# Attention scores of a tile as two 64 by 56 products on separate halves of the array's columns

**Profiler page.** The page is one execution under the profiler, slowest core; times in us unless marked ns, Lnnn a source line. Parts: engine busy times, 40 slices in busy tenths (PEclk is TensorE's granted clock), DMA queues, the critical chain, the costliest instruction groups (busy, mean ns, idle before and its releaser), DMA issues. The chain is left out here.

```text
span 628.9 us, 9668 instructions
## 1 busy us (share of the span) xinstructions
PE 607.0 (97%) x3111; PEld 443.6 (71%) x3111; DVE 469.3 (75%) x853; ACT 275.4 (44%) x461; POOL 210.8 (34%) x172
## 2 busy tenths in 40 slices
PE   7998999999999999999999999999999999989996
PEld 4456677777777777778888796666666766658884
DVE  4886987777787778476655647778778779889985
ACT  2245444445544445454444232333323333476783
POOL 2210355533345543327644330000000000026995
PEclk9999999999999999989999999999999999999999
DMA  8931666566665554000410002354334435000001
GB/s 249 355 111 55 254 234 238 193 217 219 235 258 220 196 218 160 2 0 1 132 45 0 0 2 76 98 149 122 110 106 139 122 93 152 19 1 1 1 2 59
DMA packets 26265, 76.13 MB, mean 121 GB/s; under 512 B 7056, under 2 KB 7184, under 8 KB 26240
## 3 DMA queue, kind: packets, MB, share of 16 engines
q1 hardware_dynamic: 26240, 75.82, 36.1%
HBM read 74.79 MB, written 1.02 MB: 121 GB/s over the span
## 5 line engine op out<-in xcount | busy, mean ns | idle before, releaser
L469 POOL TENSOR_TENSOR rstd<-mv,half 112x1 f32<-112x1 f32 x32 | 17.6, 550 | 238.6 <-DVE mv L843 227.3
L1310 PE MATMUL acc<-zT,woring 128*128 128x448 f32 x240 | 95.6, 541 | 0.0
L1345 PE MATMUL bank<-xT,wring 128*128 128x384 f32 (+1 forms) x304 | 90.8, 441 | 0.6 <-ACT xT L623 0.6
L489 POOL TENSOR_TENSOR regB<-regB 128x1536 bf16<-128x1536 bf16 (+1 forms) x18 | 49.8, 2768 | 123.8 <-DVE regB L956 123.8
L1345 PEld LDWEIGHTS bank<-xT,wring 128*128 128x128 f32 x304 | 53.0, 190 | 34.5 <-issue 7.8
L1310 PEld LDWEIGHTS acc<-zT,woring 128*128 128x128 f32 x240 | 43.3, 190 | 33.4 <-issue 33.4
L1357 PE MATMUL bank<-wring,xT 128*128 128x128 f32 x512 | 60.5, 276 | 0.0
L907 DVE TENSOR_TENSOR smM<-bank,causal 128x448 f32<-128x448 f32 x32 | 20.0, 624 | 53.9 <-PE bank L1425 53.1
L1357 PEld LDWEIGHTS bank<-wring,xT 128*128 128x128 f32 x512 | 58.7, 192 | 0.0
L490 POOL TENSOR_TENSOR regA<-regB 128x1536 bf16 (+2 forms) x18 | 50.9, 2827 | 2.8 <-POOL regB L489 2.2
L676 ACT ACTIVATE sm<-sm 128x28 f32<-128x28 f32 x32 | 7.2, 226 | 95.5 <-DVE sm L914 95.5
(11 more groups left out here) (193 smaller groups left out, 1260.7 us busy)
## 6 DMA issues: line engine op xcount, KB each, us to landing
wring<-wqkv SPq DMA_DIRECT2D x16, 768.0 KB, 5.3
regB<-wf SPq DMA_DIRECT2D x16, 768.0 KB, 6.7
wg<-wg SPq DMA_DIRECT2D x16, 768.0 KB, 8.0
regB<-words SPq DMA_DIRECT2D x128, 66.0 KB, 2.2
woring<-wo SPq DMA_DIRECT2D x32, 256.0 KB, 2.7
wring<-wq SPq DMA_DIRECT2D x16, 384.0 KB, 3.3
krT<-scales SPq DMA_DIRECT2D x16, 192.0 KB, 3.3
regB<-scales SPq DMA_DIRECT2D x16, 192.0 KB, 3.2
```

The source lines that it names most:

```text
L489: link(nc.gpsimd.tensor_tensor(qr[:, cc], absw[s][:, cc], qd[:, cc], ALU.add))
L1310: last = mm(acc[o][:, 0:NT], woring[s][:, o * P:(o + 1) * P], zT[:], start=False, stop=at(j, HEADS - 2))
L1345: last = mm(packed(bq, tiles), w[:, k * P:(k + 1) * P], later((spread, dense)[n](xT[:, k, :], tiles)), start=(k == 0), stop=(k == KD - 1))
```

**Starting point.**

| | before |
|---|---|
| median of 3 runs | 631.39 us (628.47 to 632.03) |
| profiled execution | 630.65 us, span 628.9 us |
| TensorE matmul busy | 607.0 us (97%), 3111 matmuls |
| TensorE weight loads busy (overlapping) | 443.6 us (71%) |
| VectorE busy | 469.3 us (75%) |
| ScalarE busy | 275.4 us (44%) |
| GpSimd busy | 210.8 us (34%) |
| granted TensorE clock | 0.997 |

**Task.**

```python
# layer 0, 16 heads of 128
scores = jnp.einsum('biph,biqh->biqp', k, q)
masked = scores * mask - jnp.float32(10000000000.0) * (1.0 - mask)
attn = jax.nn.softmax(masked / jnp.sqrt(jnp.float32(d_head)), axis=-1)
z = jnp.einsum('biqp,biph->biqh', attn, v)
# layer 1, 16 heads of 128 + 64
scores = jnp.einsum('bhqd,bhkd->bhqk', q, k) * scaling
scores = jnp.where(causal[None, None], scores, NEG)
probs = jax.nn.softmax(scores.astype(jnp.float32), axis=-1)
out = jnp.einsum('bhqk,bhkd->bhqd', probs, v)
```

**Modification.** Clips do not cross the middle of a tile: the first 64 query slots belong to the first 56 tokens, the other 64 to the other 56. Each score product of 128 slots by 112 keys becomes two of 64 slots by 56 keys; the second writes partitions 64 to 127, hence uses the other half of the array's columns. A bank then holds 56 scores for each row and tile, not 112. The rotary products are split in the same way, on quarters of the array, and come behind the plain scores of their head instead of ahead. GpSimd builds a mask `near` of 56 columns once, and VectorE's mask product and sum take 4 x 56 elements for each row instead of 4 x 112.

```diff
--- before.py
+++ after.py
@@ -37,6 +37,8 @@
 GT, GP = TT // GROUPS, 32
 CPG = GT // SEQ
 LT = CPT * (SEQ - 1)
+BLOCKS = 2
+BT, BP = TT // BLOCKS, P // BLOCKS
 NL = TILES * LT
 IN, D = 1024, 512
 KI, KD = IN // P, D // P
@@ -216,6 +218,7 @@
         ident = sb("ident", [P, P], F32)
         clip = sb("clip", [P, TT], F32)
         causal = sb("causal", [P, TT], F32)
+        near = sb("near", [P, BT], F32)
         ones = sb("ones", [P, 2], F32)
         zeros = sb("zeros", [P, D], BF16)
         seen = sb("seen", [P, SEQ], F32)
@@ -227,7 +230,7 @@
         x_in = [sem(f"x_in{t}") for t in range(TILES)]
         tok_in = [sem(f"tok_in{c}") for c in range(4)]
         cols_in, rows_in, wkva_in = sem("cols_in"), sem("rows_in"), sem("wkva_in")
-        zeros_ready, const_ready = sem("zeros_ready"), sem("const_ready")
+        zeros_ready, const_ready, near_ready = sem("zeros_ready"), sem("const_ready"), sem("near_ready")
         zeroed, x_step_ready, lat_step_ready = sem("zeroed"), sem("x_step_ready"), sem("lat_step_ready")
 
         var_ready, rstd_ready, xhat_ready = sem("var_ready"), sem("rstd_ready"), sem("xhat_ready")
@@ -301,6 +304,18 @@
         def slots(t):
 
             return slice(t * P, (t + 1) * P)
+
+        def block_slots(h, t=0):
+
+            return slice(t * P + h * BP, t * P + (h + 1) * BP)
+
+        def block_keys(h, t=0):
+
+            return slice(t * TT + h * BT, t * TT + (h + 1) * BT)
+
+        def block_scores(t):
+
+            return slice(t * BT, (t + 1) * BT)
 
         def spread(x, tiles=slice(0, TILES)):
 
@@ -460,6 +475,10 @@
                                     pattern=[[-GP, GROUPS], [-SEQ, GT // SEQ], [-1, SEQ]],
                                     channel_multiplier=1).then_inc(const_ready, 1)
             pool.wait_ge(const_ready, 1)
+            for h in range(BLOCKS):
+                last = nc.gpsimd.tensor_copy(near[block_slots(h), :], causal[block_slots(h), block_keys(h)])
+            last.then_inc(near_ready, 1)
+            pool.wait_ge(near_ready, 1)
             roots = [0]
 
             def root(t):
@@ -900,13 +919,16 @@
             embedded(2)
             embedded(3)
 
+            dve.wait_ge(near_ready, 1)
+
             def softmax(n, j, s):
                 a = A[n]
                 dve.wait_ge(a["s_done"], j + 1)
 
-                link(nc.vector.tensor_tensor(smM[:], score_bank[n][s][:, 0:NT].rearrange("p (t c) -> p t c", t=TILES),
-                                             causal[:].unsqueeze(1).to_broadcast([P, TILES, TT]), ALU.mult))
-                link(nc.vector.tensor_reduce(sm[:, 0], smM[:].rearrange("p t (b j) -> p t j b", j=SEQ),
+                masked = smM[:, :, 0:BT]
+                link(nc.vector.tensor_tensor(masked, score_bank[n][s][:, 0:TILES * BT].rearrange("p (t c) -> p t c", t=TILES),
+                                             near[:].unsqueeze(1).to_broadcast([P, TILES, BT]), ALU.mult))
+                link(nc.vector.tensor_reduce(sm[:, 0], masked.rearrange("p t (b j) -> p t j b", j=SEQ),
                                              AX.X, ALU.add))
                 link(nc.vector.tensor_tensor(sm[:, 0], sm[:, 0],
                                              unseen[n][:].unsqueeze(1).to_broadcast([P, TILES, SEQ]), ALU.add))
@@ -1367,9 +1389,12 @@
             def rotary_scores():
 
                 for t in range(TILES):
-                    for i, rows_ in enumerate((slice(0, ROPE), slice(ROPE, P))):
-                        mm(score_bank[1][i][:, tok(t)], qrT[rows_, slots(t)], krT[rows_, i, tok(t)],
-                           start=(t == 0), stop=False)
+                    for h in range(BLOCKS):
+                        for i, rows_ in enumerate((slice(0, ROPE), slice(ROPE, P))):
+                            last = mm(score_bank[1][i][block_slots(h), block_scores(t)], qrT[rows_, block_slots(h, t)],
+                               krT[rows_, i, block_keys(h, t)], start=(i == 1 and t == 0),
+                               stop=(i == 0 and t == TILES - 1))
+                return last
 
             def head(n):
                 a = A[n]
@@ -1418,12 +1443,14 @@
                     if n == 1 or not first(j):
                         last.then_inc(a["v_done"], 1)
                     pe.wait_ge(a["k_used"], j + 1)
+                    for t in range(TILES):
+                        for h in range(BLOCKS):
+                            last = mm(score_bank[n][s][block_slots(h), block_scores(t)], qT[:, block_slots(h, t)],
+                                      kT[:, block_keys(h, t)], start=(n == 0 or (s == 0 and t == 0)),
+                                      stop=(n == 0 or (s == 1 and t == TILES - 1)))
                     if n == 1 and s == 0:
 
-                        rotary_scores()
-                    for t in range(TILES):
-                        last = mm(score_bank[n][s][:, tok(t)], qT[:, slots(t)], kT[:, tok(t)], start=(n == 0),
-                                  stop=(n == 0 or t == TILES - 1))
+                        last = rotary_scores()
                     last.then_inc(a["s_done"], 1)
                     if not first(j):
                         project(n, j - 1, ps, pu)
```

**After the run.** Change in run time: -1.6%.

| | before | after |
|---|---|---|
| median | 630.81 us (4 runs, 628.47 to 632.03) | 620.49 us (4 runs, 617.96 to 621.42) |
| ratio, 95% interval | | 0.9835 [0.9811, 0.9858] |
| profiled execution, span | 630.65, 628.9 us | 621.42, 619.7 us |
| TensorE matmuls, busy | 3111, 607.0 us | 3495, 599.2 us |
| VectorE busy | 469.3 us | 451.4 us |

The change is faster by 10.3 us, twice the forecast.

The account below looks back on a forecast made before the run. TensorE was taken to bound both attention stages; 24 plain heads at -0.04 us plus 8 rotary heads at -0.5 us gave -5 us, hence 626.5 us, between 617 and 640.

Parts of the forecast that it names:

- What VectorE saves buys nothing: Both attention stages: time the narrower mask and sum save on VectorE buys nothing at the end, since TensorE bounds them.
- Two changes of shape cost 0.36 us: Plain heads: the split scores pay two changes of array shape, about 0.18 us each, leaving -0.04 us for a head.
- Eight steps of 0.06 us, 0.48 in all: Plain heads' scores: sixteen matmuls, column halves side by side, take eight steps of about 0.06 us, against 0.88 us before.
- Rotary heads gain 0.5 us: Eight heads with rotary products: scores and rotary go from 1.8 to about 1.1 us, plus 0.18 for one change more.
- The way to the other side: Scores: halves do not overlap or issue sets 0.11 us steps; plain heads lose 0.36 us, about 642 us; chance slower 0.27.

**Why the prediction had the direction and half of the size.**

The forecast was 626.5 us, 4.9 under the median then known; the kernel came to 620.49, 10.3 under the kernel before. The range (617 to 640) holds it, the size does not. The mechanism was right: products side by side on parts of the array, less a price for changing its shape. Of the 5.2 us that the sum missed, 2.1 are a term put at nothing (VectorE's), 1.9 the rotary heads and 1.2 the plain heads.

**Main cause, as measured.** The scores' products run side by side on parts of the array when neighbours in TensorE's queue lie on different parts. Before, one score matmul started 0.112 us behind the other; now two start together every 0.058 us, in the rotary products four. A plain head's scores take 0.61 us in place of 0.88. With the same products reordered so that one column half follows the other, they took 0.88 again, and the kernel lost 7.5 of its 10.3 us (628.03). The largest share comes from the eight heads of layer 1 that also compute rotary scores: values, scores, rotary products and projection take 5.34 us in place of 6.08 there, 8 x 0.74 = 5.9 us in all. The 24 plain heads bring only 0.09 us each, 2.2 in all. VectorE's narrower mask and sum bring about 2.1: with their old width put back on the changed kernel, the two attention stages together took 371.56 us against 369.41. The sum, 10.2 us, is close to the 10.32 that the stages lost between the two traces (379.73 to 369.41).

**"What VectorE saves buys nothing": wrong, 2 us.** This is the step that failed. It rested on TensorE being busy for 99% of both stages, which is an average over 16 heads. In a steady head of layer 1 TensorE comes for the softmax 8.4 to 9.8 us after the head's first score product and does not wait. In the first head it comes 5.5 us after it and waits 1.4 us, until 0.1 us after VectorE's last product for that softmax has ended. In layer 0 it is the second head: ScalarE takes its exponential, which waits for VectorE's logits, ahead of the next head's queries, and TensorE waits 1.3 us for these. After the change both waits are 0.6 us. At the end of layer 1 the wait falls from 0.9 to 0.6. The narrow mask alone, on the kernel before, shortened these waits to 0.8, 0.7 and 0.6 and left every steady head at its length (13.53 us in layer 0, 9.11 and 12.97 in layer 1). The rows for this stood in the trace of before: the list of waits has these three, with 1.4, 1.3 and 0.9 us.

**"Two changes of shape cost 0.36 us": nearly right, 0.32.** The figure was worked out from a rotary head of before, whose 24 steps took 0.37 us longer than plain ones would. For the column halves the starts of single matmuls give 0.09 us in the last step of the values, 0.04 in the first step of the scores, 0.10 in the step from the scores to the projection and 0.09 in the first step of the projection. The lengths of the neighbouring groups (3.59 to 3.68 and 3.02 to 3.11) show only 0.18 of it; the other 0.14 is inside the scores' 0.61 us. The page "TensorEngine Tiling (Array Packing)" of the Trainium skill, section Tiling Modes, says that a change of mode drains the engine. The trace agrees that every change costs time: those to and from the full array, and also the one between halves and quarters in a rotary head, where two steps take 0.158 and 0.100 us in place of 0.058.

**"Eight steps of 0.06 us, 0.48 in all": right, 0.47.** Two matmuls on two halves start every 0.058 us, and in the reordered kernel one half alone also takes 0.058 us for a single matmul. So inside the group the halves overlap fully, twice one half's rate. The page "TensorEngine Tiling (Array Packing)" of the Trainium skill, section Overview, puts the gain of one small dimension at up to two; the steps of this trace reach that, at 56 moving columns. For the plain head the sum is then 0.47 + 0.32 - 0.88 = -0.09 us, where the forecast had 0.48 + 0.36 - 0.88 = -0.04.

**"Rotary heads gain 0.5 us": right in kind, 0.74 in size.** The forecast let the sixteen steps of scores and rotary products fall from 1.8 to about 1.1 us, quarters "not fully overlapped", and added 0.18 for one more change of shape. By the starts they fall from 1.79 to 0.93 us, because four quarters step in 0.058 us just as two halves do, and the changes cost 0.11 more (0.48 in place of 0.37). Here the quarters count: with the rotary products ordered so that column halves came in turn, they took 0.90 us in place of 0.62, and the kernel 623.38.

**The way to the other side** did not come. It had two conditions. A step of 0.11 us set by the issue of twice as many instructions is excluded: the pairs step in 0.058. That halves do not overlap (642 us) was not run as such. With one column half behind the other the kernel took 628.03, but there the halves still overlapped in part and the rotary products kept their quarters, so that run does not price it.

**What stays open:** what the price of a change of shape consists of, 0.16 to 0.19 us for each; no run took it apart. The first stretch and the MLP between the layers differ by +2.4 and -1.6 us, and both go with a lower granted clock in a part of them. The early fall also came in the kernel with the rotary products reordered (0.50 from 50 to 52 us). The one in the MLP also came in the kernel before with the narrow mask alone (0.50 from 272 to 274 us, 113.66 us for that stretch), while the four kernels with the new score products kept 1.00 there and took 112.38 or 112.39. Whether the new products have a part in this is not shown, with one profiled execution of each kernel.

**What to carry to other kernels.**

Small products on separate parts of TensorE's array overlap in full if neighbours in its queue lie on different parts; with one loop order exchanged, 0.61 us became 0.88 and most of the gain was gone. Price a change of the array's shape from single starts on both sides of it (here 0.16 to 0.19 us for each change): the length of a group mixes its steps with the price at its ends. The change pays most where such changes were paid already: the heads with rotary products gained 0.74 us, the others, which paid two new ones, 0.09. An engine with slack in the steady state can still be waited for in the first and the last round of a loop: read the list of waits, not the busy share, before calling its savings worthless.

**What the runs showed of the hardware that was not expected.**

Weight loads of the two column halves start in pairs too, 0.007 us apart: in the changed kernel sixteen loads of 138 ns are done within 0.55 us, in the kernel with one half behind the other within 0.82. Four quarters cost a step no more than two halves, 0.058 us: thirty-two matmuls of 64 by 56 in 0.62 us beside sixteen of 128 by 56 in 0.61. With eight matmuls of one half queued ahead of eight of the other, the second half began 0.28 us in and did not wait for the first to be through.
